# A product on VectorE as scalar-tensor-tensor, with new instruction lists for all engines

### What does this kernel compute?

```python
def fp4_quant_dequant(x):
    xb = x.reshape(shape[:-1] + (shape[-1] // BLOCK, BLOCK))
    scale = jnp.maximum(jnp.max(jnp.abs(xb), axis=-1, keepdims=True) / 6.0, jnp.float32(1e-12))
    idx = jnp.searchsorted(_MID, jnp.abs(xb / scale))
    return (_GRID[idx] * jnp.sign(xb / scale) * scale).reshape(shape)
...
h = jax.nn.silu(fp4_linear(x, w_gate)) * fp4_linear(x, w_up)     # 704 wide
return fp4_linear(h, w_down)
...
_, h = jax.lax.associative_scan(combine, (A_bar, B_barX), axis=1) # 16 states for each of 256 channels
return jnp.sum(h * Cm[:, :, None, :], axis=-1) + D * x
...
x = x + 0.5 * _L0_ffn_ref(_layernorm(x, axis=-1), ...)
x = x + _L0_attn_ref(_layernorm(x, axis=-1), ...)
x = x + 0.5 * _L0_ffn_ref(_layernorm(x, axis=-1), ...)
```

### Which lines change?

The product of the grid values of h with the high scales (128 x 704, fp16 times bf16 into fp16) becomes a scalar-tensor-tensor with the scalar 1.0. The strings of all five engines are replaced: they hold the same pieces in another order.

```diff
--- before.py
+++ after.py
@@ -26,38 +26,38 @@
 
 ORDER = {
     "PE": """
-    S.c0 S.k0 S.k1 A.gu0 S.w0 S.w1 S.e0 S.e1 S.w2 A.gu1 A.gu2 S.w3 S.c1 S.p0 S.p1 S.w4 S.w5 A.gu3 S.w6 S.w7 S.p2
-    S.c2 A.gu4 A.gu5 S.c3 S.w8 S.p3 S.p4 S.w9 A.gu6 S.p5 S.c4 S.p6 A.gu7 C.gu0 S.w10 S.w11 S.p7 S.c5 S.p8 S.p9
-    S.w12 C.gu1 A.dn0 S.w13 C.gu2 S.c6 S.w14 S.w15 C.gu3 S.p10 A.dn1 C.gu4 S.w16 S.w17 S.p11 A.dn2 S.p12 C.gu5
-    S.c7 A.dn3 S.c8 S.p13 C.gu6 S.w18 C.gu7 S.c9 S.p14 S.w19 S.w20 S.p15 S.p16 S.p17 C.dn0 S.w21 S.w22 C.dn1
-    S.w23 S.c10 R.xt0 S.w24 S.w25 R.rb0 S.c11 S.p18 S.p19 R.bt0 S.p20 S.w26 S.c12 S.p21 S.w27 S.p22 S.p23 R.z0
-    S.w28 S.w29 S.c13 C.dn2 S.w30 S.c14 S.p24 S.p25 S.p26 S.p27 S.w31 S.c15 S.p28 C.dn3 S.p29 S.p30 S.p31
+    S.k0 S.k1 A.gu0 S.w0 S.c0 S.w1 A.gu1 S.w2 S.w3 A.gu2 A.gu3 S.c1 S.e0 S.w4 S.w5 A.gu4 S.e1 S.p0 S.p1 S.w6 S.w7
+    S.c2 S.p2 S.p3 A.gu5 S.c3 S.p4 S.p5 A.gu6 A.gu7 S.w8 S.w9 S.p6 C.gu0 S.c4 S.w10 S.w11 S.p7 S.p8 C.gu1 S.w12 S.p9
+    A.dn0 S.c5 S.w13 C.gu2 S.w14 C.gu3 C.gu4 S.w15 C.gu5 S.c6 S.p10 S.p11 A.dn1 S.w16 C.gu6 S.c7 S.w17 A.dn2 S.p12
+    C.gu7 A.dn3 S.w18 S.w19 S.p13 S.p14 S.p15 S.c8 S.c9 S.w20 S.w21 S.p16 S.p17 S.c10 S.p18 S.p19 S.w22 S.w23 R.xt0
+    S.p20 S.p21 S.w24 S.c11 S.w25 C.dn0 S.w26 R.rb0 S.c12 S.w27 C.dn1 S.p22 R.bt0 S.c13 S.p23 S.w28 S.w29 R.z0 S.p24
+    S.p25 S.c14 C.dn2 S.p26 S.w30 S.w31 S.p27 S.p28 S.p29 S.c15 C.dn3 S.p30 S.p31
     """,
     "DVE": """
-    S.k0 S.k1 S.g0 S.g1 S.p0 A.hid0 S.p1 C.xa0 C.xa1 A.hid1 C.xs0 A.am0 S.g2 A.hid2 S.g3 S.p2 S.g4 S.p3 C.xm0
-    S.g5 C.xm1 S.g6 A.hid3 A.am1 A.qs0 A.hid4 S.p4 S.p5 S.g7 A.hid5 C.qy0 C.qy1 A.qm0 A.qm1 S.p6 S.p7 S.g8 S.g9
-    A.hid6 S.p8 S.p9 A.hid7 A.am2 A.am3 A.qs1 A.qv0 S.g10 S.g11 C.hid0 S.p10 S.p11 A.qm2 A.qm3 S.g12 A.qv1
-    C.hid1 S.g13 C.am0 A.res0 A.qv2 C.hid2 S.p12 S.g14 S.g15 C.hid3 C.am1 A.res1 S.p13 C.qs0 A.qv3 S.g16 S.g17
-    C.qm0 C.hid4 A.res2 C.qm1 C.hid5 S.p14 S.p15 C.am2 C.qv0 A.res3 C.hid6 S.p16 S.p17 S.g18 C.hid7 C.qv1 C.am3
-    C.qs1 S.g19 S.g20 C.res0 S.p18 S.p19 C.qm2 S.g21 S.g22 C.res1 S.g23 S.p20 S.p21 S.g24 S.g25 N.xa0 N.xa1
-    S.p22 S.p23 R.tb0 N.xs0 C.qm3 C.qv2 R.sc0 R.cb0 S.p24 S.g26 S.g27 S.p25 S.g28 S.p26 S.p27 C.qv3 N.xm0 N.xm1
-    C.res2 S.g29 S.p28 S.p29 S.g30 S.g31 N.qy0 S.p30 S.p31 C.res3 R.dt0 N.qy1 S.y0
+    S.k0 S.k1 A.hid0 S.g0 S.g1 S.p0 A.hid1 S.g2 C.xa0 S.p1 C.xa1 A.hid2 C.xs0 S.g3 S.p2 A.hid3 S.g4 C.xm0 S.g5 C.xm1
+    A.am0 A.am1 S.p3 A.qs0 A.hid4 S.p4 S.p5 S.g6 A.hid5 C.qy0 C.qy1 A.qm0 A.qm1 A.hid6 S.g7 S.p6 A.hid7 S.p7 A.am2
+    A.am3 S.g8 S.g9 A.qv0 C.hid0 S.p8 S.g10 S.p9 A.qs1 S.g11 S.g12 C.hid1 A.qv1 A.qm2 S.p10 S.g13 A.qm3 C.hid2 C.am0
+    S.g14 C.hid3 A.res0 C.am1 C.hid4 A.qv2 S.p11 C.qs0 C.hid5 S.p12 S.p13 A.qv3 A.res1 S.g15 S.g16 C.qm0 C.qm1 C.am2
+    S.p14 C.hid6 S.g17 A.res2 C.qv0 C.hid7 S.p15 C.am3 A.res3 S.g18 S.g19 S.p16 S.p17 C.qs1 S.p18 S.p19 S.g20 S.g21
+    S.p20 S.p21 S.g22 S.g23 C.qv1 C.qm2 C.qm3 S.g24 S.p22 S.p23 S.g25 C.res0 S.g26 S.p24 C.qv2 S.p25 S.g27 N.xa0
+    C.res1 N.xa1 R.tb0 N.xs0 R.cb0 R.sc0 S.p26 S.p27 S.g28 C.qv3 S.g29 S.p28 S.p29 N.xm0 C.res2 S.g30 R.dt0 N.qy0
+    N.xm1 S.g31 S.p30 S.p31 C.res3 N.qy1 S.y0
     """,
     "ACT": """
-    S.b0 S.b1 S.b2 S.d0 S.d1 C.sq0 S.d2 A.gu0 C.ln0 A.gu1 A.gu2 S.d3 S.b3 S.d4 S.d5 S.d6 C.ax0 C.ax1 S.d7 S.d8
-    A.gu3 A.gu4 S.b4 S.b5 A.gu5 A.ah0 A.sh0 A.ah1 S.d9 S.d10 A.gu6 A.gu7 S.b6 S.b7 C.gu0 A.sh1 S.d11 S.d12 S.d13
-    S.d14 A.ah2 A.ah3 S.d15 C.gu1 C.gu2 S.b8 C.gu3 S.d16 S.d17 S.d18 C.sh0 S.d19 C.gu4 C.ah0 S.b9 C.ah1 C.gu5
-    S.b10 S.b11 S.b12 C.gu6 R.sq0 C.gu7 S.d20 S.d21 S.d22 N.sm0 S.d23 C.ah2 R.ln0 N.sq0 S.d24 S.d25 C.sh1 R.xt0
-    N.ln0 S.b13 R.rb0 S.d26 C.ah3 S.d27 R.ch0 S.b14 S.b15 S.d28 S.d29 S.d30 N.ax0 N.ax1 S.d31 R.z0 R.xh0
+    S.b0 S.b1 S.d0 S.d1 S.d2 S.b2 S.d3 A.gu0 C.sq0 S.b3 A.gu1 C.ln0 A.gu2 A.gu3 S.d4 S.d5 S.d6 C.ax0 C.ax1 S.b4 S.d7
+    A.gu4 A.gu5 A.ah0 A.sh0 A.ah1 A.gu6 S.b5 A.gu7 S.d8 S.d9 S.b6 S.d10 C.gu0 S.d11 S.d12 S.d13 S.d14 C.gu1 A.sh1
+    S.b7 A.ah2 A.ah3 C.gu2 C.gu3 S.b8 C.gu4 S.b9 S.b10 C.gu5 S.d15 C.ah0 S.d16 C.ah1 S.d17 C.gu6 S.b11 C.sh0 S.b12
+    C.gu7 S.d18 S.d19 S.d20 S.d21 S.b13 R.sq0 C.sh1 N.sm0 S.d22 R.ln0 S.d23 S.d24 C.ah2 C.ah3 N.sq0 S.d25 R.xt0
+    S.d26 S.d27 S.b14 N.ln0 R.rb0 S.b15 R.ch0 S.d28 S.d29 S.d30 R.xh0 N.ax0 R.z0 S.d31 N.ax1
     """,
     "POOL": """
-    S.bl0 C.mn0 S.bl1 S.bl2 C.ln0 S.bl3 S.bl4 S.bl5 C.xv0 C.xv1 S.bl6 C.mx0 S.bl7 C.mx1 A.mv0 A.mv1 A.sl0 A.mh0
-    A.mh1 A.qp0 A.sl1 A.mv2 A.mv3 A.qp1 A.mh2 A.mh3 A.qp2 S.bl8 S.bl9 A.qp3 C.sl0 C.mv0 C.mv1 C.mh0 C.mh1 R.mn0
-    S.bl10 C.qp0 C.qp1 R.ln0 S.bl11 C.mv2 N.mn0 S.bl12 S.bl13 C.mh2 N.ln0 C.sl1 S.bl14 S.bl15 C.mv3 C.qp2 C.mh3
-    N.xv0 N.xv1 C.qp3 N.mx0 N.mx1 R.xl0
+    S.bl0 C.mn0 S.bl1 S.bl2 C.ln0 S.bl3 S.bl4 S.bl5 C.xv0 C.xv1 C.mx0 C.mx1 A.mv0 A.mv1 A.sl0 A.mh0 A.mh1 A.qp0
+    A.qp1 S.bl6 S.bl7 S.bl8 S.bl9 A.mv2 A.mv3 A.mh2 A.sl1 A.mh3 A.qp2 A.qp3 C.mv0 C.mv1 S.bl10 S.bl11 C.mh0 C.mh1
+    C.sl0 S.bl12 R.mn0 C.qp0 S.bl13 R.ln0 C.mv2 C.mv3 N.mn0 S.bl14 S.bl15 C.qp1 N.ln0 C.mh2 C.sl1 C.qp2 C.mh3 N.xv0
+    N.xv1 R.xl0 C.qp3 N.mx0 N.mx1
     """,
     "SP": """
-    S.keep0 C.tx0 C.tx1 A.ht0 A.ht1 A.ht2 A.ht3 N.load0 C.ht0 C.ht1 C.ht2 C.ht3 N.tx0 N.tx1 C.store0
+    C.tx0 A.ht0 S.keep0 C.tx1 A.ht1 A.ht2 A.ht3 N.load0 C.ht0 C.ht1 C.ht2 C.ht3 N.tx0 N.tx1 C.store0
     """,
 }
 
@@ -731,8 +731,9 @@
                     dve.wait_ge(th_out[t % 2].sem, th_out[t % 2].at(q - 1, 16 * (t // 2 + 1)))
                 dve.wait_ge(scale_hi_ready.sem, scale_hi_ready.at(q, t // 2 + 1))
                 dve.wait_ge(grid_h.sem, grid_h.at(q, 2 * t + 2))
-                v.tensor_tensor(by_block(qh[:, t, 0:F], HB), by_block(grid[:, t % 2], HB),
-                                per_block(scale_hi[:, t * HB:(t + 1) * HB]), ALU.mult).then_inc(qh_hi.sem, 1)
+                v.scalar_tensor_tensor(by_block(qh[:, t, 0:F], HB), by_block(grid[:, t % 2], HB), 1.0,
+                                       per_block(scale_hi[:, t * HB:(t + 1) * HB]), ALU.mult,
+                                       ALU.mult).then_inc(qh_hi.sem, 1)
 
             def magic_h(q, t):
                 dve.wait_ge(abs_ready.sem, abs_ready.at(q, t + 1))
```

### Where does the old version spend its time?

How to read it: one execution, slowest core, us unless ns; L and a number is a source line. 1 busy time by engine, 2 the same in 40 slices (tenths; PEclk the granted TensorE clock), 3 DMA queues, 4 the chain that set the end, 5 groups by cost and what they waited for, 6 DMA issues and landing times. The chain is left out here.

```text
span 3705.3 us, 79121 instructions
## 1 busy us (share of the span) xinstructions
PE 3158.4 (85%) x28460; PEld 2381.3 (64%) x28460; DVE 3409.8 (92%) x5419; ACT 2995.1 (81%) x6314; POOL 2866.9 (77%) x2488
## 2 busy tenths in 40 slices
PE   0589988889988888888898988899989888898985
PEld 0266666666666666666666666666666666666763
DVE  6499999999999999999999999999999999999994
ACT  1488888888888888888888888888888888888872
POOL 2458778788887788888788877888888888888854
PEclk9799999999999999999999999999999999999997
DMA  2112222222222232222222222222222222222211
GB/s 37 29 34 46 55 44 50 58 44 55 59 48 49 51 61 44 53 56 49 49 56 56 45 57 44 53 52 61 47 52 59 48 53 50 58 51 50 51 34 41
DMA packets 551005, 184.01 MB, mean 50 GB/s; under 512 B 511319, under 2 KB 546264, under 8 KB 550616
## 3 DMA queue, kind: packets, MB, share of 16 engines
q1 hardware_dynamic: 550616, 178.96, 23.2%
HBM read 19.16 MB, written 16.78 MB: 10 GB/s over the span
## 5 line engine op out<-in xcount | busy, mean ns | idle before, releaser
L797 DVE TENSOR_TENSOR_SCAN state<-w_ps,decay 128x512 f32<-128x512 f32 x1024 | 1208.9, 1205 | 54.7 <-PE w_ps L1322 54.1
L1246 PE MATMUL gu_ps<-wgu,qxT 128*128 128x352 f16 x6144 | 1031.3, 318 | 127.9 <-ACT gate L1065 70.5
L1322 PE MATMUL w_ps<-bdif,x_parts 128*128 128x129 f16 (+1 forms) x12288 | 851.6, 222 | 130.5 <-DVE state L797 115.2
L1322 PEld LDWEIGHTS w_ps<-bdif,x_parts 128*128 128x128 f16 x12288 | 763.1, 98 | 242.9 <-issue 183.4
L1246 PEld LDWEIGHTS gu_ps<-wgu,qxT 128*128 128x128 f16 x6144 | 572.7, 99 | 515.8 <-ACT gate L1065 92.3
L1132 ACT ACTIVATE decay<-dt,A_sb 128x512 f32<-128x512 f32 x1024 | 686.5, 711 | 67.9 <-DVE state L797 43.9
L807 DVE SCALAR_TENSOR_TENSOR c_state<-state,inv_A,rep_ps 128x512 f32<-128x512 f32 x1024 | 721.0, 734 | 6.4 <-issue 2.3
L504 POOL TENSOR_TENSOR bdif<-dif,B_lo 128x516 f16<-128x516 f16 x512 | 535.2, 1058 | 169.3 <-PE w_ps L1322 169.2
L1342 PE MATMUL y_ps<-ident,c_state 128*128 128x128 f32 x4352 | 607.8, 276 | 37.0 <-DVE c_state L807 37.0
L1120 ACT ACTIVATE bdif<-dif,B_tok 128x129 f16<-128x129 f16 x2048 | 628.8, 393 | 0.0
L1342 PEld LDWEIGHTS y_ps<-ident,c_state 128*128 128x128 f32 x4352 | 500.7, 142 | 89.3 <-DVE c_state L807 50.2
(11 more groups left out here) (162 smaller groups left out, 4125.2 us busy)
## 6 DMA issues: line engine op xcount, KB each, us to landing
x_in<-in_L_attn_x SPq DMA_DIRECT2D x32, 512.0 KB, 3.8
x_s<-x_a SPq DMA_DIRECT2D x32, 512.0 KB, 3.8
out<-x_out SPq DMA_DIRECT2D x32, 512.0 KB, 3.2
qhT<-qh SPq DMA_TRANSPOSE x256, 3.5
qxT<-qx SPq DMA_TRANSPOSE x128, 3.1
hid<-in_L_ffn_w_gate SPq DMA_DIRECT2D x1, 704.0 KB
bdif<-in_L_ffn_w_up SPq DMA_DIRECT2D x1, 704.0 KB
val<-in_L_ffn_w_down SPq DMA_DIRECT2D x1, 704.0 KB, 12.7
```

The costliest lines, as they stand in the source:

```text
L797: v.tensor_tensor_scan(state[:, n % 2, gi, :], w_ps[:, gi, :], decay[:, n % 2, gi, :], 0.0, ALU.add, ALU.mult).then_inc(state_ready.sem, 1)
L1246: last = te.matmul(gu_ps[:, m, 0:FH], qxT[:, t // 2, 4 * (t % 2) + xp * G + c], wgu[:, c, wp, a:a + FH], start=begin, stop=end)
L1322: last = te.matmul(w_ps[:, gi, t * P:t * P + wide], x_parts[:, seq % 2, xp, t, gi * P:(gi + 1) * P], bdif[:, n % NB, t, bp, 0:wide], start ...
```

### What were the times without the change?

| | |
|---|---|
| time, median of 2 | 3704.97 us (3704.08 to 3705.85) |
| profiled execution | 3707.1 us, its span 3705.3 us |
| mean granted TensorE clock | 0.964 |
| VectorE (DVE) busy | 3409.8 us, 92% |
| TensorE (PE) busy | 3158.4 us, 85% |
| ScalarE (ACT) busy | 2995.1 us, 81% |
| GpSimd (POOL) busy | 2866.9 us, 77% |

### Faster or slower?

The edit cost 2.4% of the run time.

The kernel after takes 3813.56 us against 3719.98 us before (medians); the ratio is 1.0243, with a 95% interval of 1.0206 to 1.028. It is slower by 2.4%. Ratios and intervals here are taken from the fast runs alone, so they are not quite the quotients of the medians. The kernel before spreads from 3702.96 to 3761.0 us over ten runs; the two that gave 3704.97 us are among them. The profiled execution after has a span of 3811.7 us, that of before 3705.3 us: 106.4 us more.

A forecast was written before the change was run, and what follows sets the result against it. The prediction took VectorE to bound the middle of the kernel. From 3705 us it took off 7 us for the scalar-tensor-tensor form and 15 us for the new lists, giving 3683 us, with a range of 3630 to 3745.

The forecast's parts named there:

- can only win VectorE's waits: New lists on all engines: they move about the same work, so they gain only from VectorE's waits; 15 us taken.
- VectorE bounds the kernel: Middle of the kernel: VectorE sets the time, with waits of only about 76 us in the 2000 us from 1000 to 3000.
- the form is worth little (7 us): 256 products of h with the high scales: scalar-tensor-tensor runs at the same pace, an estimated 866 ns; 7 us taken.
- the hold might go with the form: Same 256 products: if the hold-up goes with the new form, 256 x 0.116 = 30 us are won; if not, nothing.
- The 100 to 150 ns between the shortest and the mean: Same products before the change: the mean of 982 ns carries this much of being held up, most likely by GpSimd.
- The first hidden tile ahead of the first scan: VectorE's wait for w_ps: the moved tile can fill about 0.5 us in each of 32 sequences, 16 us.
- The way to the slower side: Scans start about 1 us later in each of 32 sequences, product 0.1 us longer in 256 places: about 3760 us.

### Why was the prediction wrong?

The main cause of the slowdown: the new lists put the product of h with its high scales on VectorE beside GpSimd instructions that are already under way, and this product, which reads two inputs from SBUF, then stands until the GpSimd instruction ends. Its mean went from 982 to 1367 ns, 256 x 0.385 = 98.6 us, against 106.4 us between the two profiled spans and 93.6 us between the medians. The time that GpSimd's instruction still had to run when the products started, summed over the 256 in the traces, went from 49.0 to 157.0 us. With the product replaced by a one-input instruction of the same 704 elements under the same new lists, the kernel took 3692.11 us against 3813.56; with a spare one-input instruction ahead of that one, so that both last about as long as the held product, it took 3810.75 us again.

The step that failed is that the lists "can only win VectorE's waits", taken as 15 us off. The new lists alone, with the old form of the product, took 3802.93 us, 82.1 us more than the 3720.84 us of the kernel before in the same series (ratio 1.0201, 1.0132 to 1.027), with 350.8 us in the product where it was 251.3: an order changes durations and not only waits. Step by step:

- VectorE bounds the kernel. Right in the main: with the spare instruction added to the one-input kernel VectorE was busy 103.8 us longer and the span grew by 101.8 us, while GpSimd's busy time stayed the same within 8 us (2758.7 against 2751.6 us). But it is not the only thing that sets the time of a sequence: before, those at TensorE's full clock took 106.1 us and the others 110.3 (last section).
- The unheld scalar-tensor-tensor takes an estimated 866 ns for 704 elements, and the form is worth little (7 us). Right as to the size of the form: with it changed alone the shortest was 826 ns and the median 885, as with the old form (827 and 886), and the kernel took 0.9984 of before (0.9945 to 1.0023). The 7 us can't be told from nothing. That the hold might go with the form, worth up to 30 us, was not so: both forms are held alike, 1367 and 1370 ns under the new lists.
- The 100 to 150 ns between the shortest and the mean are a hold-up by GpSimd, which stays or goes. Right in kind, wrong in what it depends on, and the failed step rests on it: the hold was read as a quantity of the instruction, when it is the remainder of whatever GpSimd has under way at that moment, and hence depends on the order. By position in the middle sequences it was 0 to 0.43 us on average before and up to 1.32 us after.
- The first hidden tile ahead of the first scan fills about 0.5 us of a wait. Not borne out. In the stretch from 1000 to 3000 us the kernel before lost 28.6 us to the scans' waits for w_ps (the product on TensorE that a scan reads), in 18 waits of at most 4.4 us; the kernel after has this among its waits of VectorE:

```profile
DVE hid L711 <- PE gu_ps L1247: 48.4, 18, 3.4
DVE state L798 <- PE w_ps L1323: 25.2, 40, 0.7
```

  The waits for w_ps are shorter and more frequent and sum to nearly the same, and 2.7 us per sequence are now spent in front of the first hidden tile, waiting for gu_ps (its gate and up products on TensorE). The named waits in the stretch sum to 88.9 us where they were about 76. Over the whole span VectorE is idle 18.2 us more.
- The way to the slower side, named with 3760 us: the scans start later by about 1 us behind a gate and a table load, and the form is longer by 0.1 us. The side was right, and so was half of the mechanism. The first scan starts 5.2 us after the first c_state where it was 2.9 on average, 2.3 us later (means of 23 middle sequences), but behind gu_ps from TensorE and not behind the gate. It doesn't make the loss: the one-input kernel under the same new lists took 3692.11 us, and VectorE's added idle time is 18.2 of 106.4 us. The form added nothing.

The time of 3813.56 us lies above the range of 3630 to 3745, since no term of the sum let a duration grow with the order.

### What carries over to other kernels?

When two engines hold each other up as VectorE and GpSimd do here, a list of one engine's instructions can't be judged by waits alone. For each instruction that can be held (here the products with two SBUF inputs and the tensor-scalars, not the tensor-reduce), look at what the other engine has under way when it starts, by minimum, median and maximum of its duration and by the timeline. A wide spread (827 to 1186 ns in the middle here) marks a term that depends on the order, and an order can triple it (49.0 to 157.0 us here).

And price a reordering as a whole, since moving one such piece can move the hold to the next. With the worst-placed product of the new lists moved behind two other pieces, it fell from 2073 to 885 ns and all products together gave up 37.5 us, but a tensor-scalar took 42 us more, and the kernel took 3812.95 us, no less than without the move (3813.56). With the product made a one-input instruction under the old lists, it gave up 30.5 us, while three other groups of VectorE took 76.7 us more and the kernel got 1.75% slower than before (TensorE's granted clock was lower there too, 0.940 against 0.964, and what started it is open). So only a run tells the sum.

### What did the hardware show that was not expected?

- The hold is exact. Under the new lists a product that met a GpSimd instruction ended 0.75 us after it, in tensor-tensor and in scalar-tensor-tensor form alike: over the 256 products the median of duration less remainder is 747 ns after and 748 ns with the new lists and the old form, worked out from the two traces. A held product thus takes some 100 ns less from release to end than an unheld one of the kernel after from start to end (858 to 894 ns).
- A tensor-scalar on VectorE with one tensor input (an instruction named magic, 128x704 bf16) is held too: with one product moved in the list, it took 1.66 us in the timeline beside a GpSimd instruction, against a shortest of 0.32. The Trainium skill (SBUF — State Buffer, Who interferes with whom) puts tensor_scalar among the instructions that can take the shared pair in a 2-port mode; this hold agrees.
- A tensor-reduce of the same 704 elements, in place of the product under the new lists, was held in none of 256 places (828 to 887 ns).
- TensorE's granted clock goes with the time of a sequence. It switches between full (2.4 GHz) and half (1.2 GHz); its mean was 0.964 before and 0.923 after. Two stretches of 210 us of the kernel before and one of the kernel after (PE, PEld, DVE, ACT and POOL busy with their instructions, then the granted clock):

```profile
1420.00:1630.00 210.00, 185.16 (x1723) 140.81 (x1724) 200.51 (x324) 181.17 (x382) 173.16 (x151) 1.00 0.26 53
2000.00:2210.00 210.00, 187.68 (x1641) 140.08 (x1641) 198.72 (x314) 174.72 (x364) 164.77 (x141) 0.94 0.24 48
```

```profile
2000.00:2210.00 210.00, 188.95 (x1655) 144.19 (x1656) 198.35 (x308) 174.79 (x374) 165.59 (x144) 0.92 0.24 53
```

  At full clock VectorE gets through 324 instructions, in the other stretch of the same kernel through 314. Of the 28 sequences from the fourth on, 12 of the kernel before had full clock throughout and took 106.1 us on average; the other 16 took 110.3. After, all 28 had stretches at half clock and took 112.3.
- This is not what the held product costs, though. Two kernels had the one-input instruction in place of the product under the new lists, one of them with a spare instruction of 416 elements ahead of it; both had stretches at half clock in all 28 sequences. Without the spare instruction a sequence took 109.0 us, with VectorE busy for 103.0 and idle for 6.0 of them; with it 112.3 us, 106.2 busy and 6.1 idle, and in the kernel after 112.3 us, 106.6 busy and 5.7 idle. How much of the loss comes on top because the clock fell more often, and why it did, no run separates.
